# Gate logits from extra columns of the value and output weights, a new order of stages in the second stage, bias rows split on GpSimd and bias fold on VectorE

### What is the reference?

```python
h  = patches @ W.T + b                                # tokens, 768 -> 256
h  = h + ssm(layernorm(h))                            # scan over the tokens
x  = layernorm(h)
y1 = ln(x + mha(x, in_proj_w, in_proj_b, out_proj_w, out_proj_b), ln1_g, ln1_b)
gates = softmax(y1 @ wg)                              # 8 logits per row
idx   = argmax(gates)                                 # one expert per row, the first CAP rows kept
y     = (disp @ w1[e] + b1[e]) @ w2[e] + b2[e]        # no activation between w1 and w2
h  = h + ln(y1 + gate * y, ln2_g, ln2_b)
```

### Which lines change?

- **Gate.** The transposes of y1, their copy and the gate products are gone from stage two. The value weights get eight more columns, wg scaled by ln1_g, and the output weights eight more, the output matrix times those. The value and output products are 264 columns wide, and the extra columns of both, summed, are the gate logits before the layernorm; ScalarE, GpSimd and VectorE apply mean, reciprocal deviation and constants on 8 columns per row.
- **Preparation.** The extra columns are made at the end of stage one, from the weights in SBUF, by VectorE, TensorE and ScalarE. The high and low weights lie with a wider stride for it.
- **Order of stage two.** All engines take a group's stages in a new order, with one more step from first to last. The first step is 0 instead of -1. Scores and the second half of the values share a PSUM bank; so do rank order and projection.
- **Bias rows.** The split of the eight bias rows into high and low parts goes from VectorE to GpSimd, in five operations.
- **Bias fold.** In stage one, b1 times w2 is summed on VectorE into one tile of 128x256 (eight operations per expert, in four groups of the six), and TensorE sums the partitions by one product with ones, instead of eight products per expert.
- Stage one's semaphores are cleared and freed before stage two.

The diff, cut to its core:

```diff
+                def sum_bias(k):
+
+                    if k.slot(FOLD) >= 2 and k.valid(FOLD * NE):
+                        e = k.turn(FOLD)
+                        if k.slot(FOLD) == 2:
+                            wait(dve, w2_first, (e + 1) * 16)
+                            wait(dve, w2_loaded, (e + 1) * 16)
+                            wait(dve, fb_ps, e)
+                        for f in range((k.slot(FOLD) - 2) * 2, (k.slot(FOLD) - 1) * 2):
+                            w, b = w2s[:, f * D:(f + 1) * D], w2s[:, FK * D + f:FK * D + f + 1]
+                            if f == 0:
+                                v.tensor_scalar(acc[:], w, b, None, ALU.mult).then_inc(acc_done, 1)
+                            else:
+                                wait(dve, acc_done, e * FK + f)
+                                v.scalar_tensor_tensor(acc[:], w, b, acc[:], ALU.mult, ALU.add).then_inc(acc_done, 1)
+
                 def fold_bias(k):
-                    if k.slot(FOLD) == 0 and k.back(1).valid(FOLD * NE):
+                    if k.slot(FOLD) == 1 and k.back(2).valid(FOLD * NE):
                         e = k.turn(FOLD) - 1
                         wait(dve, fb_ps, e + 1)
                         row = b12[:, bass.ds(e, 1), :].rearrange("p a d -> p (a d)")
...
-                    for m, stage in ((k.back(5), scale_x), (k.back(5), shift_x), (k.back(3), of(scan, 0)),
+                    for m, stage in ((k, sum_bias), (k.back(5), scale_x), (k.back(5), shift_x), (k.back(3), of(scan, 0)),
                                      (k.back(3), of(scan, 1)), (k.back(4), residual), (k.back(1), scale_h),
                                      (k.back(1), shift_h), (k.back(2), split_u), (k, of(hidden, 0)), (k, of(stats_h, 0)),
                                      (k.back(3), split_s), (k.back(4), stats_x), (k.back(4), mean_x),
-                                     (k, of(hidden, 1)), (k, of(stats_h, 1)), (k, of(mean_h, 0)), (k, of(mean_h, 1)),
-                                     (k, fold_bias)):
+                                     (k, of(hidden, 1)), (k, of(stats_h, 1)), (k, of(mean_h, 0)), (k, of(mean_h, 1))):
                         if m.valid(NG):
                             stage(m)
+                    fold_bias(k)
+                    if isinstance(k.t, int) and k.c == NG + 2:
+                        gate_weights()
+
+                def gate_weights():
+                    dve.wait_ge(fold_ps, NE)
+                    dve.wait_ge(w1_loaded, 16 * NE)
+                    v.tensor_tensor(diag.rearrange("p (i t) c -> p i t c", t=FT),
+                                    rows_c[:, 2:5, :].rearrange("p i (t c) -> p i t c", t=FT),
+                                    ident[:].unsqueeze(1).unsqueeze(1).to_broadcast([P, 3, FT, P]), ALU.mult).then_inc(col_in, 1)
+                    dve.wait_ge(col_in, 1)
+                    v.tensor_reduce(cols_g[:], diag[:], AX_X, ALU.add).then_inc(col_in, 1)
+                    dve.wait_ge(col_in, 2)
+                    v.tensor_tensor(gg[:], wg_sb[:], c_g1.unsqueeze(2).to_broadcast([P, FT, NE]), ALU.mult).then_inc(pre_in, 1)
+                    w_o2 = [w[:, W_OUT:W_OUT + FT * OS].rearrange("p (t c) -> p t c", t=FT)[:, :, 0:D].bitcast(F32)
+                            for w in (wh, wl)]
+                    v.tensor_tensor(wo[:], w_o2[0], w_o2[1], ALU.add).then_inc(pre_in, 1)
+                    v.memset(ones_f[:], 1.0).then_inc(pre_in, 1)
+                    for i, c in enumerate((c_be1, c_bo)):
+                        v.tensor_copy(spread[:, i * FT:(i + 1) * FT], c.unsqueeze(2).to_broadcast([P, FT, P])).then_inc(pre_in, 1)
...
                 run(dve, step, 0, NG + 5, 6, 42, FOLD)
+                dve.wait_ge(g_hi, 1)
+                v.tensor_tensor(gate_part(wl, W_QKV + 3 * D, QS), gg[:], gate_part(wh, W_QKV + 3 * D, QS).bitcast(F32),
+                                ALU.subtract).then_inc(g_lo, 1)
+                dve.wait_ge(wog_ps, 1)
+                v.tensor_copy(wog[:], ps_h[0][:, 0:FT * NE].rearrange("p (t e) -> p t e", t=FT)).then_inc(wog_out, 1)
+                v.tensor_copy(sums[:], ps_h[0][:, FT * NE:(FT + 3) * NE].rearrange("p (i e) -> p i e", i=3)).then_inc(sums_out, 1)
+                dve.wait_ge(g_hi, 2)
+                v.tensor_tensor(gate_part(wl, W_OUT + D, OS), wog[:], gate_part(wh, W_OUT + D, OS).bitcast(F32),
+                                ALU.subtract).then_inc(g_lo, 1)
...
-                    if k.slot(FOLD) == 4:
-                        wait(pe, fb_out, e)
-                        wait(pe, b1_pair, e + 1)
-                    for f in range(again * FK // 2, (again + 1) * FK // 2):
-                        if part < FT:
+                    if part < FT:
+                        for f in range(again * FK // 2, (again + 1) * FK // 2):
                             last = nc.tensor.matmul(ps_f[:, part * D:(part + 1) * D],
                                                     w1s[:, f * D + part * P:f * D + (part + 1) * P],
                                                     w2s[:, f * D:(f + 1) * D], start=(f == 0), stop=(f == FK - 1))
-                        else:
-                            last = nc.tensor.matmul(ps_fb[:], b1p[:, f, :], w2s[:, f * D:(f + 1) * D],
-                                                    start=(f == 0), stop=(f == FK - 1))
...
+                def fold_sum(k):
+
+                    if k.slot(FOLD) == 0 and k.back(1).valid(FOLD * NE):
+                        e = k.turn(FOLD) - 1
+                        wait(pe, acc_done, (e + 1) * FK)
+                        wait(pe, fb_out, e)
+                        nc.tensor.matmul(ps_fb[:], ones_2[:], acc[:], start=True, stop=True).then_inc(fb_ps, 1)
...
+                    fold_sum(k)
...
                 run(pe, step, 0, NG + 4, 6, 48, FOLD)
+                pe.wait_ge(fold_out, NE)
+                pe.wait_ge(h_done, 2 * NG)
+                pe.wait_ge(pre_in, 2)
+                for t in range(FT):
+                    for i in range(FT):
+                        last = nc.tensor.transpose(ps_f[:, t * D + i * P:t * D + (i + 1) * P], wo[:, i, t * P:(t + 1) * P], ident[:])
+                last.then_inc(turned, 1)
+                pe.wait_ge(pre_in, 5)
+                mm, ps_g = nc.tensor.matmul, ps_h[0]
+                for t in range(FT):
+                    mm(ps_g[:, FT * NE:(FT + 1) * NE], ones_f[:], gg[:, t, :], start=(t == 0), stop=(t == FT - 1))
+                for t in range(FT):
+                    mm(ps_g[:, (FT + 1) * NE:(FT + 2) * NE], spread[:, t, :], wg_sb[:, t, :], start=(t == 0), stop=(t == FT - 1))
+                for t in range(FT):
+                    mm(ps_g[:, (FT + 2) * NE:(FT + 3) * NE], spread[:, FT + t, :], gg[:, t, :], start=(t == 0), stop=(t == FT - 1))
+                pe.wait_ge(turned_out, 1)
+                for i in range(FT):
+                    for t in range(FT):
+                        last = mm(ps_g[:, i * NE:(i + 1) * NE], wo_t[:, t, i * P:(i + 1) * P], gg[:, t, :],
+                                  start=(t == 0), stop=(t == FT - 1))
+                last.then_inc(wog_ps, 1)
...
-            b_0, b_1, b_3, b_4 = (pb(f"b_{i}", [P, 512]) for i in (0, 1, 3, 4))
-            ps_s = pb("ps_s", [P, 512])
+            b_z, b_v = pb("ps_z", [P, 2, 512]), pb("ps_v", [P, 2, 512])
+            b_1, b_4 = (pb(f"b_{i}", [P, 512]) for i in (1, 4))
+            ps_s = b_v[:, 1, :]
             ps_o = pb("ps_o", [P, 2, 512])
             b_2 = ps_o[:, 1, :]
-            ps_r = pb("ps_r", [P, 512])
-            logit = ps_r[:, 0:2 * NE].rearrange("p (s e) -> p s e", s=2)
-            order = ps_r[:, 256:256 + 2 * NE].rearrange("p (s e) -> p s e", s=2)
+            order = b_z[:, 1, 272:272 + 2 * NE].rearrange("p (s e) -> p s e", s=2)
...
+                def xg_out(m):
+                    wait(act, Q["v_ps"], m.n() + 1)
+                    wait(act, Q["xg2"], m.n() - 1)
+                    A(xg[:, m.slot(2)], b_v[:, :, D:D + NE], ACT.Copy).then_inc(Q["xg"], 1)
...
                 def x_hi(m):
                     wait(act, Q["x2T"], m.n() + 1)
+                    for done in ("v_ps", "q_ps", "k_ps"):
+                        wait(act, Q[done], m.n())
                     A(xh[:], b_2, ACT.Copy).then_inc(Q["x2hi"], 1)
...
-                def y1t_out(m):
-                    wait(act, Q["y1T_ps"], m.n() + 1)
-                    wait(act, Q["logit_ps"], m.n())
-                    A(y1t[:], b_0[:], ACT.Copy).then_inc(Q["y1T"], 1)
-
                 def step(k):
-                    for m, stage in ((k.back(3), z_norm), (k.back(2), o_hi), (k.back(1), exps), (k, v_out),
-                                     (k, lambda m: qk_out(m, "q_ps", q, 0, "q_out")),
-                                     (k.back(3), y1t_out), (k, lambda m: qk_out(m, "k_ps", kk, FT, "k_out")),
-                                     (k.back(-1), x_hi), (k.back(1), et_out), (k.back(3), e_log)):
```

(147 more changed lines are left out.)

89 lines of the change are left out of this document (54 added, 35 removed).

### What did one profiled run look like?

The page is one execution under the profiler, slowest core; times in us unless marked ns, Lnnn a source line. Parts: engine busy times, 40 slices in busy tenths (PEclk is TensorE's granted clock), DMA queues, the critical chain, the costliest instruction groups (busy, mean ns, idle before and its releaser), DMA issues. The chain is left out here.

```text
span 1354.4 us, 37450 instructions
## 1 busy us (share of the span) xinstructions
PE 1261.2 (93%) x11810; PEld 1147.7 (85%) x11811; DVE 1020.7 (75%) x2787; ACT 737.2 (54%) x1515; POOL 718.3 (53%) x966
## 2 busy tenths in 40 slices
PE   2999999999999999589999999999999984999995
PEld 1999999999999999489999999999999983666663
DVE  4577778887777787747777777777777765699997
ACT  3455555555555555445555555555555541477775
POOL 1655666666656665303444444444444443277776
PEclk9999999999999999889999999999999985999998
DMA  7435454545454543202223322332223224677773
GB/s 235 147 121 168 149 163 132 163 137 178 145 182 117 178 117 98 96 28 83 96 93 101 101 93 96 99 99 95 93 97 101 97 79 133 183 215 234 226 230 121
DMA packets 97044, 180.07 MB, mean 133 GB/s; under 512 B 12319, under 2 KB 62497, under 8 KB 95970
## 3 DMA queue, kind: packets, MB, share of 16 engines
q1 hardware_dynamic: 82244, 138.66, 34.1%
q0 software_dynamic: 13312, 39.75, 8.0%
q10 hardware_dynamic: 1440, 1.07, 0.3%
HBM read 112.69 MB, written 67.80 MB: 133 GB/s over the span
## 5 line engine op out<-in xcount | busy, mean ns | idle before, releaser
L476 POOL TENSOR_TENSOR xl<-xf,xh 128x512 fp32r<-128x512 f32 x141 | 179.2, 1299 | 204.6 <-ACT xh L402 204.6
L297 PE MATMUL ps_h<-wh,xh 128*128 128x256 f32 x588 | 166.3, 283 | 4.9 <-DVE xl L611 4.9
L297 PE MATMUL ps_h<-wh,xl 128*128 128x256 f32 x588 | 166.2, 283 | 0.0
L297 PE MATMUL ps_h<-wl,xh 128*128 128x256 f32 x588 | 166.0, 282 | 0.0
L851 ACT ACTIVATE zn<-z,nm_z,rs_z 128x256 f32<-128x256 f32 x98 | 53.6, 594 | 200.7 <-DVE nm_z L982 200.7
L1323 POOL DMA_INDIRECT out<-res,c_idx x106 | 116.5, 1099 | 61.6 <-issue 46.2
L920 POOL DMA_INDIRECT bins<-rows,slot_i x98 | 100.7, 1028 | 60.1 <-POOL slot_i L914 45.2
L1471 PE MATMUL c_ps_y<-w,yt 128*128 x424 | 116.9, 398 | 6.5 <-issue 4.1
L297 PEld LDWEIGHTS ps_h<-wh,xh 128*128 128x128 f32 x588 | 111.8, 190 | 5.7 <-DVE xl L611 5.7
L297 PE MATMUL b<-x2h,wh 128*128 128x256 f32 x392 | 114.7, 293 | 0.0
L297 PEld LDWEIGHTS ps_h<-wl,xh 128*128 128x128 f32 x588 | 111.7, 190 | 0.0
(11 more groups left out here) (255 smaller groups left out, 4409.4 us busy)
## 6 DMA issues: line engine op xcount, KB each, us to landing
xf<-xt SPq DMA_DIRECT2D x49, 768.0 KB, 5.3
row<-bins SPq DMA_DIRECT2D x106, 257.5 KB
h_dram<-h1b SPq DMA_DIRECT2D x49, 256.0 KB, 5.3
x_dram<-x2o SPq DMA_DIRECT2D x49, 256.0 KB, 5.4
x<-x_dram SPq DMA_DIRECT2D x98, 128.0 KB, 2.8
rows<-h_dram SPq DMA_DIRECT2D x98, 128.0 KB, 2.8
w1s<-w1t SPq DMA_DIRECT2D x8, 1024.0 KB, 6.8
w2s<-w SPq DMA_DIRECT2D x8, 516.0 KB, 5.4
```

Source lines behind the costliest of these rows:

```text
L297: last = nc.tensor.matmul(out_ps, a, b, start=(i == 0), stop=(i == len(terms) - 1))
L476: last = nc.gpsimd.tensor_tensor(xl[:, p, part], xf[:, p, part], xh[:, p, part].bitcast(F32), ALU.subtract)
```

### How fast was the old version?

| | before |
|---|---|
| median of 3 runs (range) | 1353.25 us (1352.43 to 1354.72) |
| profiled execution: own time, span | 1356.27 us, 1354.4 us |
| busy share of the span: TensorE, VectorE, ScalarE, GpSimd | 93%, 75%, 54%, 53% |
| 100 to 500 us, inside stage one, busy: TensorE, VectorE | 400.0, 318.8 us of 400 |
| 670 to 900 us, inside stage two, busy: TensorE, VectorE, ScalarE, GpSimd | 230.0, 171.2, 122.4, 112.5 us of 230 |
| groups passed from 680 to 1060 us | 35, so 10.86 us each |
| 560 to 580 us, between the stages, busy: TensorE, VectorE | 4.1, 12.9 us of 20 |

### What was expected?

The kernel was taken as bound by TensorE nearly all the way. Stage two -53, bias fold -17, split -9, and gate-weight work with the extra pipeline step +10 sum to -69 us, giving 1284 us, between 1262 and 1314.

### Did it help?

New time over old: 0.9559, so faster.

| | before | changed |
|---|---|---|
| median (range) | 1352.95 us (1352.43 to 1354.72) | 1293.70 us (1292.10 to 1294.97) |
| ratio, 95% interval | | 0.9559 (0.9543 to 0.9576) |
| span of the profiled execution | 1354.4 us | 1293.2 us |

What follows compares the result with a forecast made beforehand.

Steps and rivals of the forecast that it cites:

- TensorE work taken out where TensorE sets the pace: Stage two: y1's transposes (0.43 us) and gate products (0.89 us) leave each group; over 49 groups -53 us.
- The eight extra columns: Stage two: they lengthen 24 products of 256 columns, 0.12 us each, by a thirty-second, 0.1 us in all per group.
- waits for the softmax: Stage two: scores share a bank with values, so the softmax stands between them; 0.1 us per group left for such waits.
- The split of the bias rows: Between the stages: moved from VectorE to GpSimd, it runs beside the fill of stage two, -9 us.
- The gate preparation and the extra step: Gate-weight work at stage one's end costs about 5 us; one more pipeline step, partly filled, about 5; +10 us together.
- The bias fold: Stage one: one of eight bias products per expert stays, -21 us; VectorE's 26 us more binds in some groups, so -17.
- The way to a slower kernel: Stage two: VectorE sets the pace at 11.2 us per group, about 1365 us; slower by over 0.2% had chance 0.07.

### Why was the prediction right, and which of its terms were not?

**The main cause: TensorE work taken out where TensorE sets the pace.** The prediction held that TensorE paces stage two and that four transposes of y1 and the gate products, 1.32 us per group by the starts of the instructions, leave it; for 49 groups it forecast 53 us less (its own terms, 10.86 to 9.75 us, make 54). Measured, from VectorE's first z (the sum that a group's projection ends in) to its last: 45.7 us less, 47.5 with the drain behind it. With transposes and products of the same shapes put back into the changed kernel, a group went from 9.79 to 11.11 us in the steps written out ahead of the loop, exactly their 1.32 us, and from 10.09 to 11.11 us inside the loop; the kernel went from 1293.7 to 1348.0 us. The new order of stages therefore brought none of the steady gain: with the old work in it, the same 48 groups took 527.6 us against 523.7 in the old order.

**What was given back per group.** 1.32 us left, but the group fell only from 10.72 to 9.79 us in the written-out steps and from 10.85 to 10.09 in the loop, where 9.75 was forecast. The eight extra columns cost 24 times 0.004 us, 0.1 us, as predicted. Most of the rest comes from the new order. The scores and the product with the values work on 64 rows; before they stood side by side, now the queries stand between them. Timeline of PE of the changed kernel:

```profile
815.61 0.28 PE L311 MATMUL b<-x2h,wl 128*128 128x256 f32 x1
815.82 1.15 PE L1288 MATMUL ps_v<-k,q 64*64 64x64 f32 x32
816.90 0.66 PE L1217 MATMUL ps_o<-ident,o 128*128 128x128 f32 x4
```

By the starts of the single instructions, 0.21 us pass from the last wide product to the first 64-row product behind it, against 0.12 between two wide ones, and 0.15 us from the last 64-row product to what follows, against 0.05 between the two kinds of 64-row products before. TensorE now passes in and out twice per group instead of once. Keys and queries, one run of products before (2.92 us), take 1.51 and 1.61 us, 0.2 us more; the scores and the transposes that now stand behind them take 0.2 us more; the other stages changed by under 0.1 us each. With the 1.32 us this makes 0.95 us less; 0.93 was measured. The prediction had left 0.1 us per group for waits for the softmax; TensorE shows no gap in these steps, and what was lost lies between its own products.

The remaining 0.3 us inside the loop was not forecast, and is the term that was missing. It is a gap of about 0.44 us on TensorE at each turn of the loop of two groups, and one of 0.2 us ahead of the product with the values; with four groups in a turn the larger gap was gone and the 48 groups took 468.1 us instead of 478.0.

**The split of the bias rows: the step that failed.** The prediction held that the split of the eight bias rows into high and low parts, moved to GpSimd, runs beside the fill of stage two and gives 9 us. Two things were wrong. First, on VectorE it had cost less than its 9.7 us: in the kernel before ScalarE had finished x2h, the high part of group 0's input, only at 574.48 us, so the low part that VectorE makes from it, at 578.65 us, came 4.2 us late. Second, on GpSimd it takes 22.3 us and is in the way: GpSimd makes x2b of group 0 (its input plus a bias) after it, the load of group 2 waits for the buffer that this frees, and TensorE stood 7.86 us for that load. With the split back on VectorE the kernel took 1288.2 us, with the split cut to one operation 1286.2 us, against 1293.7. So the move cost 5.5 us instead of saving 9. GPSIMD Engine Reference, of the Trainium skill, gives 4497 ns on GpSimd against 2293 ns on VectorE for an add of two fp32 operands of 2048 elements (section 3.1, Elementwise — side-by-side cycle accounting); the traces here have 4.50 against 2.28 us for a subtraction of that length. Its section 4.1, Engine selection, calls operations with one input roughly line-rate on GpSimd; here the cast took 1.88 us against 1.99 us on VectorE in the kernel before, but the two multiplications by a column took 5.45 and 5.43 us against 2.17 us for one on VectorE (1.27 us with the split put back there), and the measurement decides.

**The gate preparation and the extra step: 10 us forecast, about 3 found.** The prediction gave the making of the gate's extra columns 5 us and one more step of the pipeline 5 us. From VectorE's last nrm_x, the end of stage one's layernorm, to the first z the changed kernel takes 8.4 us more than before, where the prediction had 1 us more for split, preparation and step together. With the split cut to one operation this stretch was 37.9 us, 1.2 us less than before. If the old split's 4.2 us are all gone from it, preparation and extra step add 3 us here; of these, VectorE's last gate instruction ends 2.7 us after its last nrm_x. No run took the two apart from each other. The error of about 7 us here hid half of the error on the split, which was 14 us: 9 us less forecast, 5.4 us more found.

**The bias fold: -17 forecast, -19.0 measured, with two errors that cancel.** The prediction counted seven of eight bias products per expert at 0.38 us, the price of a fold product, 2.7 us, and 0.5 us per expert back for a VectorE that binds in some groups. With the fold alone on the kernel before, the six groups of an expert fell by 4.0 us: a bias product took 0.455 us from start to start (four in 1.82 us), not 0.38, and without it the 24 products of the group's last stage took 2.82 us instead of 2.93. In the changed kernel the cycle falls by only 2.6 us; so 1.5 us came back instead of 0.5. There VectorE does bind in one group. Timeline of DVE of the changed kernel, two groups without a fold; in the first, h1o, the stage's output, waits for TensorE's ps_y, in the second it follows VectorE's own scans without a wait:

```profile
308.28 1.39 DVE L573 TENSOR_TENSOR_SCAN xs<-decay,xs,bu 128x256 f32<-128x256 f32 x2 [0.17 <-ACT bu L459]
310.22 0.69 DVE L620 TENSOR_TENSOR h1o<-ps_y,hb 128x512 f32<-128x512 f32 x1 [0.55 <-PE ps_y L311]
...
311.02 1.30 DVE L610 SCALAR_TENSOR_TENSOR nrm_a<-mv_a,nrm_a 128x2 f32<-128x2 f32 x1
...
319.01 2.38 DVE L573 TENSOR_TENSOR_SCAN xs<-decay,xs,bu 128x256 f32<-128x256 f32 x2 [0.17 <-issue]
321.31 0.66 DVE L620 TENSOR_TENSOR h1o<-ps_y,hb 128x512 f32<-128x512 f32 x1
...
322.07 0.42 DVE L610 SCALAR_TENSOR_TENSOR nrm_a<-mv_a,nrm_a 128x2 f32<-128x2 f32 x1
```

POOL of the changed kernel at the same time:

```profile
309.76 3.81 POOL L528 TENSOR_TENSOR xl<-xf,xh 128x512 fp32r<-128x512 f32 x3 [3.98 <-ACT xh L447]
...
319.49 4.24 POOL L528 TENSOR_TENSOR xl<-xf,xh 128x512 fp32r<-128x512 f32 x3 [2.98 <-ACT xh L447]
```

The pair of scans takes 1.39 us while GpSimd is idle and 2.38 us beside GpSimd's tensor operations, and the tiny nrm_a takes 1.30 us in the first of these groups, where its shortest in this kernel is 0.16. SBUF — State Buffer, of the Trainium skill (SBUF: two separate sides), says that a VectorE operation with two SBUF inputs and a GpSimd operation that reads SBUF lock each other out for a whole instruction; the rows agree, but no run here took GpSimd's operations away. After the first cycle, one scan in each cycle of six groups is long in this way in the changed kernel, and none is in the cycles of 60.6 us with the fold alone; that the 1.5 us went there is likely, and not shown. A long nrm_a is no mark of the changed kernel: it took 1.22 us on average before.

**The way to a slower kernel did not come.** It was VectorE setting the pace of stage two at 11.2 us per group, for about 1365 us in all. VectorE is busy 8.4 us of each group of 10.09 us, and TensorE 316.5 of 320 us.

### What carries over to other kernels?

Where an engine has no idle time, price what leaves it by the starts of its neighbours in the trace, and then look for what the new form gives back: wider operands, more passes between products of 128 and of 64 rows, the turn of a loop. Before work is moved to an idle engine, list what that engine must do first in the next stage and which buffers wait for that; 22 us of work on an engine that is 53% busy stopped TensorE for 8 us through one buffer. A term that cancels against another is no evidence: the fold came out right only in sum, and a second error hid half of the one on the split. Both are luck.

### What did the runs show that was not expected?

- The turn of a loop showed on TensorE as 0.44 us of idle time ahead of its first product, 16 times in 320 us with two groups in a turn, and not at all with four groups in a turn or with 1.32 us more TensorE work per group.
- GpSimd's multiplication of 2x2048 elements by a column took 5.4 us, longer than its addition of two such operands (4.5 us).
- A scan of 128x256 on VectorE took 0.67 to 0.76 us in stage one, but 1.71 us or more in one place of most cycles of the changed kernel, beside a GpSimd operation.
- TensorE took 0.21 us from a product of 256 or 264 columns to a 64-row product behind it, and 0.15 us from a 64-row product to what follows, against 0.12 and 0.05 us between neighbours of one kind. An order of stages that parts the 64-row products pays this twice per group.
